# Preparation of the second batch moved ahead of the first score rows, and more expert products between the one-hot products

**Profile.** The page is one execution under the profiler, slowest core; times in us unless marked ns, Lnnn a source line. Parts: engine busy times, 40 slices in busy tenths (PEclk is TensorE's granted clock), DMA queues, the critical chain, the costliest instruction groups (busy, mean ns, idle before and its releaser), DMA issues.

```text
span 452.4 us, 9701 instructions
## 1 busy us (share of the span) xinstructions
PE 399.2 (88%) x3027; PEld 223.8 (49%) x3027; DVE 388.3 (86%) x1596; ACT 291.0 (64%) x530; POOL 236.7 (52%) x409
## 2 busy tenths in 40 slices
PE   4387998998989899999989898999999977898995
PEld 4242443454435444444544454454554565686774
DVE  6879899989898988889888989899899687799866
ACT  1314876777878887787778787888878743352210
POOL 3453776666486557666664765565236310365130
PEclk9875999999999999999999999999999999998599
DMA  8952351071217023520622170235000133687383
GB/s 266 299 146 71 105 107 60 14 173 37 83 60 163 2 93 103 109 83 14 167 44 83 49 175 0 96 106 105 25 2 1 70 141 140 221 312 298 124 279 95
DMA packets 32660, 51.14 MB, mean 113 GB/s; under 512 B 2912, under 2 KB 24992, under 8 KB 31136
## 3 DMA queue, kind: packets, MB, share of 16 engines
q1 hardware_dynamic: 29328, 46.97, 34.5%
q10 hardware_dynamic: 2512, 1.97, 1.6%
q0 software_dynamic: 768, 1.57, 1.2%
HBM read 21.08 MB, written 29.36 MB: 111 GB/s over the span
## 4 chain that ended last, share of the span: by engine, by line
PE 50%; DVE 22%; ACT 12%; issue 7%; POOL 5%; DMA 2%; ACTq 0%; DVEq 0%; POOLq 0%
PE PVB L513 12%; PE ROWB L488 10%; PE CHB L501 8%; ACT YS L761 7%; PE MB L553 5%; DVE JUNK L978 5%; PE ROWB L653 3%; PE CHB L653 3%; PE MB L545 2%; PE MB L521 2%; ACT PARTS L755 2%; POOL YS L892 2%; DVE NMX L992 2%; POOL RES L880 2%; PE MB L534 1%
## 5 line engine op out<-in xcount | busy, mean ns | idle before, releaser
L978 DVE CUSTOM_DVE_ANT_0 JUNK<-ROWB,TRI 128x384 bf16<-128x384 f32 (+3 forms) x512 | 220.1, 485 | 20.3 <-PE ROWB L488 18.3
L761 ACT ACTIVATE YS<-CHB 128x512 f32<-128x512 f32 x320 | 173.2, 615 | 31.7 <-PE CHB L501 30.8
L892 POOL TENSOR_SCALAR_AFFINE_SELECT YS<-YS 128x256 f32<-128x256 f32 x256 | 101.4, 407 | 118.9 <-ACT YS L761 113.3
L488 PE MATMUL ROWB<-YS 96*128 96x384 bf16 (+3 forms) x512 | 119.8, 307 | 4.2 <-DVE MX L978 3.9
L501 PE MATMUL CHB<-YS 104*128 104x384 bf16 (+3 forms) x512 | 115.2, 304 | 6.2 <-ACT YS L761 5.3
L513 PE MATMUL PVB<-YS,VP 128*32 128x512 f32 (+3 forms) x1024 | 95.2, 442 | 0.8 <-POOL YS L892 0.7
L488 PEld LDWEIGHTS ROWB<-YS 96*128 96x128 bf16 x512 | 43.4, 98 | 74.2 <-DVE MX L978 43.5
L501 PEld LDWEIGHTS CHB<-YS 104*128 104x128 bf16 x512 | 45.6, 99 | 35.1 <-ACT YS L761 14.5
L755 ACT ACTIVATE PARTS<-RES 128x512 bf16<-128x512 f32 x48 | 30.4, 634 | 23.8 <-POOL RES L880 11.6
L721 ACT ACTIVATE YS<-MB 8x1024 bf16<-8x1024 bf16 x32 | 32.5, 1016 | 14.9 <-PE MB L534 13.5
L978 DVE DVE_READ_ACCUMULATOR2_ANT MX<- 128x1 f32 x512 | 42.0, 82 | 0.0
(11 more groups left out here) (145 smaller groups left out, 473.8 us busy)
## 6 DMA issues: line engine op xcount, KB each, us to landing
expert_outputs<-YS SPq DMA_DIRECT2D x24, 512.0 KB, 3.1
YS<-parts_scratch SPq DMA_DIRECT2D x28, 384.0 KB, 6.6
parts_scratch<-PARTS SPq DMA_DIRECT2D x16, 384.0 KB, 2.7
parts_scratch<-PARTS SPq DMA_DIRECT2D x16, 256.0 KB, 2.4
X<-in_x SPq DMA_DIRECT2D x8, 256.0 KB, 5.6
xn_scratch<-XN2S SPq DMA_DIRECT2D x8, 256.0 KB, 2.0
XS<-xn_scratch SPq DMA_DIRECT2D x8, 256.0 KB, 3.3
parts_scratch<-PARTS SPq DMA_DIRECT2D x15, 128.0 KB, 1.7
```

Of the source, the lines that this page charges most:

```text
L488: last = pe.matmul(ROWP[BANK[u]][:, col:col + keys], QP[par][0:ROWS_K, pair, P * qb:keys], KZ[par][i % 2][0:ROWS_K, pair, 0:keys], start=T ...
L761: act.activation(PT[s % 2][:, c, :], CH[BANK[c]], ACT.Exp).then_inc(exp_done, 1)
L892: pool.affine_select(out=v, in_=v, pattern=[[0, 2], [1, P]], compare_op=ALU.is_ge, fill=0.0, base=0, channel_multiplier=-1).then_inc(causa ...
L978: last = dve.tensor_tensor_reduce(out=JUNK[BANK[u]][:, col:col + n], in0=ROWP[BANK[u]][:, col:col + n], in1=TRI[:, T - n:T], scale=1.0, sc ...
```

**Timings so far.**

| | before |
|---|---|
| median of three runs | 457.95 us |
| profiled execution, its own time | 454.14 us |
| its span | 452.4 us |
| PE / DVE / ACT / POOL busy | 88% / 86% / 64% / 52% |
| mean granted TensorE clock | 0.962 |

**Reference program.**

```python
x = x + attn(layernorm(x))      # 16 heads of 8 channels, rotary q and k, causal softmax, projection
xn = layernorm(x)
gates = sinkhorn(xn @ gate_w)   # 8 experts, 8 rounds of row and column normalisation
gv, idx = top_k(gates.T, 64)    # each expert takes the 64 best of the 512 tokens of a batch
out = (xn[idx] @ experts) * (gv > 0.5)
y = zeros.at[idx].set(out)      # where two experts take a token, the later one stays
x = x + y
```

**Modification.** In the prologue VectorE no longer clears VP nor one of the KZ buffers, and the statistics of batch 1 follow directly on the normalisation of batch 0. GpSimd now clears VP and both later KZ buffers and normalises batch 1. The load of x for batch 1 goes ahead of the rotary table; x of batches 5 to 7 and the expert weights are issued after the first rows. TensorE projects batch 1 before it waits for anything of the first rows, with other counts of warm-up transposes. In the tail, two quarters of experts stand ahead of the one-hots and one behind every second one-hot (17 in all, 6 before), and the load of the next batch's tokens into XS no longer waits for the save of the tile before it.

```diff
@@ -392,14 +395,14 @@
             sp.dma_start(IDF[:, :], ident).then_inc(ident_loaded, 16)
             sp.dma_start(WQKV[:, :], w_qkv).then_inc(weights, 16)
             sp.dma_start(WSWAP[:, :], w_swap).then_inc(weights, 16)
-            sp.dma_start(ROPE[:, :, :], rope).then_inc(weights, 16)
+            sp.dma_start(Xv[1], xv[1]).then_inc(x_second, 16)
+            sp.dma_start(ROPE[:, :, :], rope).then_inc(rope_loaded, 16)
             sp.dma_start(TRI[:, :], tri).then_inc(tables, 16)
             sp.dma_start(SMALL[:, :], small).then_inc(tables, 16)
             sp.dma_start(WPROJ[:, :], w_proj).then_inc(later_weights, 16)
             sp.dma_start(WGATE[:, :], gate_w).then_inc(later_weights, 16)
-            for b in range(1, B):
-                sp.dma_start(Xv[b], xv[b]).then_inc(x_second if b <= EARLY else x_rest, 16)
-            sp.dma_start(WEXP[:, :, :], experts.rearrange("e d o -> d e o")).then_inc(later_weights, 16)
+            for b in range(1 + EARLY, PRESENT + 1):
+                sp.dma_start(Xv[b], xv[b]).then_inc(x_rest, 16)
 
             for w, n in ((0, 0), (1, 0), (0, 1), (1, 1), (0, 2)):
                 store_part(sp, 0, 0, w, n)
@@ -407,8 +410,13 @@
             first_rows(sp, 0, 0, 2)
             sp.wait_ge(stored[1], 48)
             first_rows(sp, 0, 2, PAIRS)
-            sp.wait_ge(built, 9)
+            for b in range(PRESENT + 1, B):
+                sp.dma_start(Xv[b], xv[b]).then_inc(x_last, 16)
+            sp.dma_start(WEXP[:, :, :], experts.rearrange("e d o -> d e o")).then_inc(later_weights, 16)
+            sp.wait_ge(built, 5)
             for i in range(2):
+                if i == 1:
+                    sp.wait_ge(later_clear, 2)
                 for h in range(2):
                     for j in range(2):
                         r = MAX_ROW + 4 * j + 2 * h
@@ -447,13 +455,14 @@
                 save_outputs(n)
             save_xn2(B - 1)
             for b in range(2, B):
-                for n in range(TB * (b - 2), TB * (b - 1)):
+                for n in range(TB * (b - 2), TB * (b - 1) - 1):
                     if n >= DENSE_END - 1:
                         save_outputs(n)
                 sp.wait_ge(y_full, TB * (b - 1))
                 if b == B - 1:
                     sp.wait_ge(xn2_saved, 16 * B)
                 load_xn2(b)
+                save_outputs(TB * (b - 1) - 1)
 
             def save_result(b):
                 sp.wait_ge(chain, max(selected_by(n) for n in range(TB * b, TB * b + TB)))
@@ -574,9 +583,9 @@
                     pe.transpose(PVB[:, 0:P], IDF[:, :], IDF[:, :])
 
             pe.wait_ge(ident_loaded, 16)
-            warm_up(18)
+            warm_up(20)
             xn_transposed(0)
-            pe.wait_ge(weights, 48)
+            pe.wait_ge(weights, 32)
             pe.wait_ge(misc_free, 1)
             for w, bank in zip((WQKV[:, 0:C], WSWAP[:, 0:C], WQKV[:, C:2 * C], WSWAP[:, C:2 * C]), FIRSTB):
                 pe.matmul(bank, w, XNT[:, :], start=True, stop=True).then_inc(first_full, 1)
@@ -584,17 +593,15 @@
                 last = pe.matmul(FIRSTB[4][:, C * t:C * t + C], XNT[:, P * t:P * t + P], WQKV[:, 2 * C:3 * C],
                                  start=True, stop=True)
             last.then_inc(first_full, 1)
-            pe.wait_ge(ln_rstd, 2)
-            warm_up(8)
+            warm_up(4)
             xn_transposed(1)
+            warm_up(16)
             pe.wait_ge(misc_free, BANK_TURN["xnT", 1] + 1)
             pe.wait_ge(first_turned, 2)
             pe.matmul(CH[0], WQKV[:, 0:C], XNT[:, :], start=True, stop=True).then_inc(first_full, 1)
             pe.matmul(CH[2], WQKV[:, C:2 * C], XNT[:, :], start=True, stop=True).then_inc(first_full, 1)
-            pe.wait_ge(later_weights, 48)
-            pe.wait_ge(built, 9)
-            pe.wait_ge(stored[1], 48)
-            warm_up(16)
+            pe.wait_ge(built, 5)
+            warm_up(8)
             for u in range(NU):
                 score_rows(0, 0, 0, u)
             pe.wait_ge(one_rows, 128)
@@ -608,6 +615,8 @@
 
             def one(bt):
                 b, par = bt.b, bt.par
+                if b == 1:
+                    pe.wait_ge(later_weights, 48)
                 for s in range(4):
 
                     nb, npar, ns = (b, par, s + 1) if s < 3 else (b + 1, 1 - par, 0)
@@ -701,6 +710,7 @@
             pe.wait_ge(topi_ready, 1)
             pe.transpose(MB[:, 0:B * E], TOPF[:, :, :].rearrange("p a j -> p (a j)"),
                          IDF[0:B * E, 0:B * E]).then_inc(it_ready, 1)
+            experts_next(2)
 
 
             for j in range(B * E // 2):
@@ -709,9 +719,9 @@
                     last = pe.matmul(MB[:, B * E * t + 2 * j:B * E * t + 2 * j + 2], OH[j % 8][:, P * t:P * t + P],
                                      RANKC[:, MID:MID + 2], start=True, stop=True)
                 last.then_inc(onehot_used, 1)
-                if j in (4, 8, 12, 16, 20, 24):
+                if j % 2 == 1 and j < B * E // 2 - 1:
                     experts_next(1)
-            experts_next(4 * (B * TB - DENSE_HELD) - 6)
+            experts_next(4 * B * TB - step[0])
 
 
         @block.scalar
@@ -777,14 +787,15 @@
                 cut(0, i, 0)
                 cut(1, i, 0)
             store_part(act, 0, 0, 1, 2)
-            act.wait_ge(built, 9)
+            xn_taken(1)
+            act.wait_ge(built, 5)
+            act.wait_ge(stored[1], 48)
+            first_rows(act, 1, 0, 2)
+            first_rows(act, 1, 2, PAIRS)
+            act.wait_ge(later_clear, 4)
             act.wait_ge(first_full, 5)
             spread_v(VP[0][:, :].rearrange("p (t v) -> p t v", t=TB)[:, :, VS:VS + 2 * H * VS],
                      FIRSTB[4].rearrange("p (a c) -> p a c", a=TB))
-            act.wait_ge(stored[1], 48)
-            first_rows(act, 1, 0, 2)
-            first_rows(act, 1, 2, PAIRS)
-            xn_taken(1)
             cut(0, 0, 1)
             cut(0, 1, 1)
@@ -892,13 +903,21 @@
                 pool.affine_select(out=v, in_=v, pattern=[[0, 2], [1, P]], compare_op=ALU.is_ge, fill=0.0,
                                    base=0, channel_multiplier=-1).then_inc(causal_done, 1)
 
+            pool.memset(ONER[:, :, :], 1.0).then_inc(built, 1)
+            pool.memset(KZ[0][1][:, :, :].rearrange("p a t -> p (a t)").bitcast(U32), 0).then_inc(built, 1)
             rstd(1, ln_stats, MV[:, 0:TB], RSTD[:, 0:TB], None, ln_rstd)
-            pool.wait_ge(xn_ready, 1)
-            pool.memset(ONER[:, :, :], 1.0).then_inc(built, 1)
+            rstd(2, ln_stats, MV[:, TB:2 * TB], RSTD[:, TB:2 * TB], None, ln_rstd)
+            pool.drain()
+            normalize_x(0, TB, 1)
+            pool.wait_ge(resid[1], 3)
+            for h in range(2):
+                pool.memset(KZ[1][h][:, :, :].rearrange("p a t -> p (a t)").bitcast(U32), 0).then_inc(later_clear, 1)
+            rstd(3, ln_stats, MV[:, 2 * TB:(PRESENT + 1) * TB], RSTD[:, 2 * TB:(PRESENT + 1) * TB], None, ln_rstd)
             for i in range(2):
-                pool.memset(KZ[i][1][:, :, :].rearrange("p a t -> p (a t)").bitcast(U32), 0).then_inc(built, 1)
-            rstd(2, ln_stats, MV[:, TB:2 * TB], RSTD[:, TB:2 * TB], None, ln_rstd)
-            rstd(3, ln_stats, MV[:, 2 * TB:(PRESENT + 1) * TB], RSTD[:, 2 * TB:(PRESENT + 1) * TB], None, ln_rstd)
+                pool.memset(VP[i][:, :], 0.0)
+                pool.drain()
+                ones = VP[i][:, :].rearrange("p (t v) -> p t v", t=TB)[:, :, VS:VS + 2 * H * VS]
+                pool.memset(ones.rearrange("p t (h d) -> p t h d", d=2 * VS)[:, :, :, HD], 1.0).then_inc(later_clear, 1)
             for w in range(2):
                 pool.wait_ge(first_turned, 3 + w)
                 pool.nop(nofuse=True)
@@ -949,7 +968,6 @@
         @block.vector
         def _(dve):
             dve.memset(KZ[0][0][:, :, :].rearrange("p a t -> p (a t)").bitcast(U32), 0).then_inc(built, 1)
-            dve.memset(KZ[1][0][:, :, :].rearrange("p a t -> p (a t)").bitcast(U32), 0).then_inc(built, 1)
 
             def tile_of(b, t):
                 return X[:, bass.ds(4 * b + t, 1), :].rearrange("p a c -> p (a c)")
@@ -1023,18 +1041,19 @@
             extras = {"q": lambda b: turn(b, "q", 0), "k": lambda b: turn(b, "k", 1),
                       "proj": add_attention, "logits": clip_logits}
 
+            def later_statistics(lo, hi):
+                tiles = slice(TB * lo, TB * hi)
+                statistics([X[:, t, :] for t in range(TB * lo, TB * hi)], ST[:, tiles], MV[:, tiles], ln_stats)
+
             dve.wait_ge(x_first, 16)
             statistics([X[:, t, :] for t in range(TB)], ST[:, 0:TB], MV[:, 0:TB], ln_stats)
             dve.wait_ge(ln_rstd, 1)
             for t in range(TB):
                 last = dve.tensor_scalar(XN[:, t, :], X[:, t, :], MV[:, t, 0:1], RSTD[:, t:t + 1], ALU.subtract, ALU.mult)
             last.then_inc(xn_ready, 1)
-            for i in range(2):
-                dve.memset(VP[i][:, :], 0.0)
-                dve.drain()
```

(26 more changed lines are left out.)

**Estimate beforehand.** The prediction took the landing of the first rows to bound the start and VectorE's adds and tiles the tail; 457.9 - 5 (start) - 4 (tail) = 449 us, range 444.5 to 455.

**Outcome.** The edit saved 1.6% of the run time.

The changed kernel takes 450.12 us at the median of four runs (447.08 to 450.95), against 457.28 us for the kernel before beside it (455.94 to 457.95). The ratio is 0.9844 with a 95% interval of 0.9801 to 0.9887: 7.2 us less. The profiled execution of after took 450.95 us, its span is 449.1 us.

A forecast was written before the change was run, and what follows sets the result against it.

The forecast's parts named there:

- the 4 for the tail: Tail: eight last tiles end at about 443.8 instead of 449.3, a gain of 5.5 us, of which 4 counted.
- the 5 for the start: Start: first score rows at about 26 us instead of 31.02, a gain of 5 us and none beyond.
- The 1 us for the two clears of VP: Start: VectorE loses two clears of VP ahead of the first rotation, worth about 1 us.
- The clock in the one-hots: Tail: with 17 quarters in and before the one-hots instead of 6, the clock, 0.50 before, stays up.
- The way to a slower kernel: One-hots: clock falls anyway, 15 quarters take 21 us instead of 10, about 459 us; slower by over 0.5% 0.05.
- VectorE's making of the one-hots then still paces them: One-hots: with the clock up, VectorE sets their pace, and eleven quarters fewer remain behind.
- the next limit: Tail: VectorE, its 16 adds from 425.87 taking 4.3 us, then about 1.7 us per tile of the last eight.
- the 5.5 us of the first sum: Tail: gain before discount, eight tiles from 430.2 ending at about 443.8 where they ended at 449.3.
- The discount for loads and saves: Tail: only 4 of the 5.5 us counted, because the last loads and saves still share the queues.

**Why the prediction was right, and where its steps were not.**

The forecast was 449 us with a range of 444.5 to 455; measured were 450.12 us against 457.28, and 448.64 against 455.91 when repeated. The main cause of the 7.2 us: the reordered start gives most of them, the denser tail the rest. With the new start alone and the old tail the kernel took 450.75 us against 455.56 (4.8 less, by the interval 3.6 to 7.4), with the new tail alone and the old start 453.98 (1.6 less, 1.3 to 3.8). The forecast expected 9 us, 5 from the start and 4 from the tail, and the 4 for the tail are the term that was too large. That the 5 for the start came out so near is in part luck.

**The start was forecast at 5 us and gave 4.8, but for other reasons than stated.** The forecast had the score rows of the first batch begin at 26 us instead of 31.0, and passed all of it on. They began at 26.5, so that only their landing was left held for these rows; the step that failed is that their gain passes on whole. The change had also put the load of three batches of x and of the expert weights ahead of eight small loads of ones, on the same queue. The first of those eight took 4.69 us to issue, the last was issued at 34.1 us, and TensorE waited 3.0 us for them; the first chunk of scores came only 2.0 us earlier (39.12 against 41.16). With the ones issued first it came at 36.53 us, 4.6 us ahead of before, and the kernel took 446.96 us, 8.6 less than the 455.56 us of before beside it, where the change alone has 7.2 less. The page "DMA: Bandwidth & Descriptors" of the Trainium skill says, under "Queues, rings and completion order", that on each DMA engine descriptors are consumed in ring order, which agrees with small loads being held up by large ones ahead of them; what exactly held the 4.69 us issue no run here separates.

What filled the gap up to 4.8 us was in no term of the forecast. In the profiles the new start alone is worth 2.7 us (spans of 449.7 and 452.4 us). In the old start TensorE idles 1.2 us between its warm-up and the first transposes, and its first products then run at either of two speeds: a projection product averages 0.6 us in the profile of the kernel before, and 1.0 us in a run with the same start, where the score rows came at 33.8 us instead of 31.0. Filling that wait with six more warm-up transposes and changing nothing else took the kernel before from 455.91 to 453.73 us, 2.2 us. The new start brings the first tiles 1.4 us sooner, since VectorE clears one KZ buffer less ahead of the statistics, so that the warm-up runs straight into the transposes, and all five traces with the new start have products of 0.6 us. The 2.7 us of the profiles plus the 2.2 us of the filled wait would make up the 4.8 (an estimate, as the two weren't taken apart within the new start). That the slow products lift the median of before is inferred and stays open: its only traced execution has products of 0.6 us, and those of 1.0 us delayed the tail by 3.5 us where they were seen, which would put before at about 457.6 us. That is near the 457.28 us of its first four runs, but above the 455.56 and 455.91 of its longer series.

**The 1 us for the two clears of VP came to 0.8.** The first rotation starts at 11.57 us instead of 12.35. It could have started sooner, but VectorE waited 2.59 us for the rotary table, which the change had moved behind a load of x. The first projection product was done at 10.35 us, so about 1.2 us of that wait were lost to the table (an estimate); they are in no term of the forecast.

**The clock in the one-hots stayed up, as forecast.** The granted clock there is 1.00, where it was 0.50 for most of them; with the new start kept and the old tail put back, 6 quarters among the one-hots, it was 0.50 again and a quarter took 1.20 us instead of 0.68. The way to a slower kernel, that the clock falls in the one-hots all the same, didn't come about. But "VectorE's making of the one-hots then still paces them" failed: with a quarter behind every second one, TensorE paces them. VectorE waited 1.78 us for the last product, and from the transpose of the indices to the last one-hot product the stretch takes 12.7 us (409.11 to 421.8) where it took 11.4 (411.47 to 422.9).

**The tail was forecast at 4 us after a discount; in the profiles it gives 3.7 or 0.9, at the median 1.6.** The 1.6 us are those of the new tail alone; on top of the new start it gives about 2.4 (7.2 less 4.8). VectorE was named as the next limit, by its 16 adds and 1.7 us a tile; that was right. The step that failed is that nothing more would follow from it. TensorE has only three pairs of banks for the last tiles. It now fills them before VectorE's adds are done, idles 3.4 us, and in the profile of after its clock falls behind that: two tiles took 3.75 and 3.03 us instead of 1.9 each. The tail then takes 37.0 us, against 37.9 before. With 30 idle transposes in that wait, and the wait itself kept, it takes 34.0 us and the kernel 447.15 us, 8.4 less than the 455.56 us of before beside it. That is 1.2 us more than the change alone gave, and not 3.0. A reason is that the clock doesn't fall every time: in a second traced execution of the changed kernel TensorE idled 3.53 us, the clock stayed up and the tail took 34.2 us. Of the 5.5 us of the first sum, 1.3 went to the longer one-hots, which leaves 4.2; measured without the fall are 37.9 - 34.2 = 3.7. The discount for loads and saves was close in size, but TensorE waits for no load there; the term that was left out is the clock behind the wait. The tail has two edits, the denser quarters and the load of tokens that no longer waits for a save (before, TensorE waited 0.62 us for such a load); they were not tried apart.

The Trainium skill's page "TensorE: Matmul & The Clock Gate" says in its Part 1 that the gate looks at recent activity on a timer of its own that isn't reset when a kernel starts. That agrees with the runs: of two executions of the same changed kernel, with waits of 3.40 and 3.53 us at the same place, the clock was at half behind the first and full behind the second.

**What to carry to other kernels.**

When an engine gets faster, look for the next place where it has to wait, and ask what its clock does there: the low clock of one stage was lifted and came back, in one of two traced executions, 10 us later (one-hots done at 421.8 us, half clock from 431.8), at a wait that the change had made. When large loads are moved behind something, look through the whole queue for small loads that stand after them and that somebody needs soon. And before a sum is made from one profile, compare its time with the median: here the profiled execution of before was 3.1 us faster than its median, and what made it so, probably the speed of the first products, was also a part of what the change removed.

**What the runs showed of the hardware that was not expected.**

Half-speed products don't always show in the granted clock. With the old start and the new tail, the projection products between 8 and 18 us averaged 1.0 us instead of 0.6, with this row (the stretch in us, its length, busy us of PE, PEld, DVE, ACT and POOL with counts, granted clock, DMA share, GB/s):

```profile
12.00:14.00 2.00, 2.00 (x4) 0.88 (x3) 0.96 (x3) 0.00 (x0) 2.00 (x2) 1.00 0.80 235
```

The clock stands at 1.00, while the two products that begin at 12.94 us took 1.92 us together. In the profile of before such a pair took 1.02 us at this stage, and 2.08 us later on, where the granted clock was 0.50. The page "TensorE: Matmul & The Clock Gate" of the Trainium skill warns under "Seeing it yourself" that such trace events on trn2 have been observed to be unreliable. The durations are those of a low clock; no run here shows it in another way.

Filling an idle stretch of 1.2 us ahead of the first real products was worth 2.2 us at the median (455.91 to 453.73), though the engine waited for its data as before. No single profile shows where these 2.2 us lie.
